# A narrow step of the second-to-last panel joined to the last one, the end of the kernel added in quarters, and a reordered front, in a two-product graph kernel

## The chip, the cores and the metric

The kernel runs on one core of a Trainium2 chip. The metric is device time in microseconds (us), the median of the runs; lower is better. Everything is in 32-bit floats.

## The reference

`x` is 5120 x 64, `adj` is 5120 x 5120 and read once (105 MB). The first 2048 rows are users, the other 3072 items, each with its own weight, diagonal and two scalars.

```
hn = relu(layernorm(x))
e  = par[0]*par[1] * (diag[:,None] * hn @ W) + hn      # users and items apart
h  = adj @ (adj.T @ e)
out = x + (h - mean(h)) * rsqrt(var(h) + 1e-5) * gamma + beta + hn
```

## The kernel before

The 5120 rows lie as 40 tiles of 128 rows. `adj` is cut into ten panels of 512 columns (`W`); a panel has 40 tiles of 128 x 512 and lies in one of two halves of `work`. For each panel p three things happen:

- **The first product.** `add_pairs` (PE, L752; `add_quads` at L731 for panel 0, which is read in two halves of 256 columns) adds the panel's part of v = adj.T @ e, pair of tiles by pair of tiles, into a bank of `rest_sum`.
- **The turning.** As soon as PE has used a pair, VectorE (DVE) turns its 32 x 32 squares in place (`turn`, L533). With the panel complete, `turn_v` (L542, L545, L547) makes `v_t`, and ScalarE (ACT, L446 and L451), GpSimd (POOL, L341) and, in the last panel, also DVE (L621) copy it into `v_rep`, the weights of the second product. ACT's `keep_v` (L436) saves the sums of the first eight pairs in `v_first`.
- **The second product.** `wide_step` (L786, 16 rounds over 32 tiles, into `h_sum`) and `narrow_step` (L805, the other eight tiles, into columns of the `rest_sum` banks, or of `h_sum` for panels 0 and 8) give adj @ v transposed. The wide sums stay in PSUM from panel 1 to panel 8 and are added to `h_acc` by `take_wide` (L556); the narrow ones are added panel by panel by `take_narrow` (L569, L571).

PE runs its program in the order that is written at the end of the file: for p from 2 to 9 it adds the first eight pairs of panel p (`WIDE_AT`), does the narrow and the wide step of p-1, and adds the other twelve pairs. In panel 9 the narrow step of panel 8 stands behind the pairs instead. Then come the last panel's own steps: `half_step(0)` and `half_step(1)` (L839, 16 tiles each, into the four banks of `rest_sum`, called `early`, and of `h_sum`, called `late`), `rest_step` (L850, the eight narrow tiles into `early`), and between them `flip_group` (L905), which turns sums back to rows for the closing layernorm in four groups of eight tiles. `take_part` (L630) adds a half step's sums to `h_acc`, `take_last` (L638) those of the narrow tiles. The last eight tiles are turned and folded with gamma by PE (L930), squared by ACT (L482), summed (L674), rooted (L487), inverted (L681) and added to `xr` row block by row block (L688) in two halves of four tiles, then stored by ACT's queue (L492). The four groups pass through L468, L642, L472, L647, L652 and POOL's L348 and L350 and are stored by SP's queue (L267).

At the front, `x` comes in five chunks of eight tiles. For a chunk c, DVE centers it (L499, L501), ACT squares it (`square`, L365), DVE sums (L506), ACT roots (`root`, L369) and clips (`clip`, L380), PE turns it (`flip_rows`, L710), ACT takes it (`take_turned`, L375), PE multiplies by W (`multiply`, L721), DVE scales the product (`take_product`, L519), and POOL scales the clipped rows (`scale_h`, L304) and adds both into `e` (`add_h`, L310). POOL's L298 scales the diagonals by the two scalars, once for users and once for items. Panel 0's wide step is `first_wide`: its first half needs the eighth turning of panel 0 and the `v_rep` blocks that ACT moves (L421 to L427); it runs between quads 2 and 3 of the panel's second half:

```
            add_quads(1, 0, QUADS_AHEAD)
            first_wide(0, range(AHEAD))
            add_quads(1, QUADS_AHEAD, QUADS)
```

Order across engines is by semaphores alone, written out by hand.

Of the kernel before, what the change touches and what calls it, by code (L numbers as in the profile page):

```python
# [5 lines left out]
F32 = mybir.dt.float32  # L6
# [4 lines left out]
P = 128  # L11
# [10 lines left out]
def build(nc, x, adj, W_u, diag_u, par_u, W_i, diag_i, par_i, ln_gamma, ln_beta, out):  # L22
# [18 lines left out]
    TAKE_FIRST = 12  # L41
# [6 lines left out]
    QUADS_AHEAD = 3  # L48
# [3 lines left out]
    with ExitStack() as ctx:  # L52
        def sb(name, shape, dt=F32):
            return ctx.enter_context(nc.sbuf_tensor(name, shape, dt))

        def bank(name):
            return ctx.enter_context(nc.psum_tensor(name, [P, 512], F32))
# [47 lines left out]
        h_sum = [bank(f"h_sum{g}") for g in range(G)]  # L105
# [67 lines left out]
        last_taken = sem("last_taken")  # L173
        fin_flipped = sem("fin_flipped")
# [57 lines left out]
        def _(sp):  # L232
# [30 lines left out]
            for m in range(TAIL):  # L263
                sp.wait_ge(y_ready, m + 1)
                for h in range(2):
                    first = group_tile(m, h)
                    sp.dma_start(tiles_of(out_users, out_items, first, 4), xr[:, first:first + 4, :]).then_inc(stored, 16)  # L267
            sp.wait_ge(stored, 16 * (2 * TAIL + 2))

        @block.gpsimd  # L270
        def _(pool):
# [25 lines left out]
            for kind, part in ((0, slice(0, TU)), (1, slice(TU, T))):  # L297
# [21 lines left out]

            for c in range(CHUNKS):  # L320
                scale_h(c)
                add_h(c)
# [21 lines left out]
            for m in range(TAIL):  # L344
# [5 lines left out]
                nc.gpsimd.tensor_tensor(rows, rows, z.rearrange("p (k h) d -> p k h d", h=2), ALU.add).then_inc(y_ready, 1)  # L350

        @block.scalar
        def _(act):
# [40 lines left out]
            square(2)  # L394
            take_turned(2)
            root(1)
            clip(1)
            square(3)
            root(2)
            take_turned(3)  # L400
            clip(2)
            square(4)
            root(3)
            clip(3)
            take_turned(4)
            root(4)
            clip(4)
# [81 lines left out]
            for half in range(2):  # L489
                first = 2 * WIDE + NARROW // 2 * half  # L490
                act.wait_ge(last_ready, NARROW // 2 * half + NARROW // 2)
                act.dma_start(tiles_of(out_users, out_items, first, NARROW // 2),  # L492
                              xr[:, first:first + NARROW // 2, :]).then_inc(stored, 16)

        @block.vector
        def _(dve):
# [61 lines left out]
            def take_narrow(p):  # L558
# [3 lines left out]
                if 0 < p < PANELS - 2:  # L562
                    dve.wait_ge(v_kept, p)
# [58 lines left out]
            turn(last_p, TAKE_AT, PAIRS)  # L622
            take_narrow(last_p - 1)

            def take_part(banks, part, first, count):
                dve.wait_ge(last_done, part + 1)
                for g in range(G):
                    rows = h_acc[:, first:first + count, g, :]
                    sums = banks[g][:, 0:count * SQ].rearrange("p (t r) -> p t r", r=SQ)
                    nc.vector.tensor_tensor(rows, sums, rows, ALU.add).then_inc(h_taken, 1)  # L630


            def take_last(half):
                dve.wait_ge(last_done, 3)
                first, end = NARROW // 2 * half, NARROW // 2 * half + NARROW // 2
# [21 lines left out]
            dve.wait_ge(narrow_taken, G * last_p)  # L657
            take_part(early, 0, 0, HALF)
            fin_sum(0, 1)
            fin_sum(1, 2)  # L660
            fin_scale(0)
            fin_scale(1)
            take_part(late, 1, HALF, HALF)
            fin_sum(2, 3)
            fin_sum(3, 4)
            fin_scale(2)
            take_last(0)
            take_last(1)
            fin_scale(3)

# [12 lines left out]
            def last_rows(half):  # L683
                dve.wait_ge(fin_rstd, TAIL + half + 1)
                for k in range(NARROW // 2):
                    t = NARROW // 2 * half + k
                    row = xr[:, 2 * WIDE + t, :]
                    nc.vector.scalar_tensor_tensor(row, last_bank[half][:, P * k + D:P * k + P], fin[:, 2, TAIL, t:t + 1], row,  # L688
                                                   ALU.mult, ALU.add).then_inc(last_ready, 1)
# [4 lines left out]
            last_rows(0)  # L694
            last_inverse(1)
            last_rows(1)

        @block.tensor
        def _(pe):
# [119 lines left out]
            def wide_step(p):  # L819
# [5 lines left out]
                for j in range(BLOCKS):  # L825
                    for g in range(G):
                        last = wide_sums(p, g, j, j == 0, j == BLOCKS - 1)
                last.then_inc(wide_done, 1)
# [16 lines left out]
            def rest_step(banks, blocks):  # L845
                for k in blocks:
                    for g in range(G):
                        for h in range(2):
                            j = BLOCKS // 2 * h + k
                            last = nc.tensor.matmul(  # L850
                                banks[g][D * h:D * h + D, 0:NARROW * SQ].rearrange("d (t r) -> d t r", r=SQ),
                                block_of(last_p, g, j), rows_of(last_p, 2 * WIDE, NARROW, g, j),
                                start=k == 0, stop=k == BLOCKS // 2 - 1)
# [100 lines left out]
```

## Time and profile before

| what | value |
|---|---|
| median of 3 runs | 382.07 us (381.95 to 382.17) |
| profiled execution, its own time | 382.05 us |
| its span | 380.2 us |
| PE, DVE, ACT, POOL busy, share of the span | 97%, 75%, 18%, 14% |
| matmuls | 5802 |
| read from HBM | 106.29 MB, 283 GB/s over the span |
| granted TensorE clock, mean | 0.997 |

The profiled execution's time is 1.8 us more than its span: what lies around the program. A 32-bit matmul is two instructions in the trace, so `x128` there is 64 in the program. A row gives start, duration, engine, line, operation and tiles, and in brackets the idle time before it and what ended it. DVE's durations overlap a little: the next instruction's start is shown before the last one's end.

### The profile page before, as it was taken

To read this page: it belongs to the slowest core of one execution; us is meant where nothing else is said; L and a number is where in the kernel's file an instruction comes from. 1 tells how busy PE (TensorE), PEld (TensorE's weight loads), DVE (VectorE), ACT (ScalarE), POOL (GpSimd) and SP (SyncE) were. 2 spreads that over 40 slices of the span, in tenths; PEclk is the share of its full clock that TensorE was granted. 3 is DMA by queue.
4 is the path that set the end of the run, shared out by engine and by line. 5 is a ranking of instruction groups with operands and counts; after the bars stand their busy time and mean duration, and the time that the engine had idled before them with its cause. 6 is when DMAs were issued, how large, how long until landed. Compare 5 with 4: busy or idle time off the path is not lost.

```text
span 380.2 us, 12554 instructions
## 1 busy us (share of the span) xinstructions
PE 369.2 (97%) x5802; PEld 222.6 (59%) x5802; DVE 284.1 (75%) x336; ACT 69.4 (18%) x177; POOL 54.9 (14%) x87
## 2 busy tenths in 40 slices
PE   8989999999999999999999999999999999999993
PEld 5644456676665466456645654674566456456982
DVE  6998979794699099639936990996399269849756
ACT  5620320500050005002300500050022005001121
POOL 6749400100010001001000100010010001001055
PEclk9999999999999999999999999999999999999998
DMA  8999999969795898789597958988795989920012
GB/s 243 351 344 351 386 386 387 383 215 386 278 387 173 320 359 307 270 276 390 187 388 281 388 181 308 366 296 278 280 391 176 393 279 386 382 102 2 5 45 97
DMA packets 60868, 108.40 MB, mean 285 GB/s; under 512 B 2544, under 2 KB 14064, under 8 KB 60816
## 3 DMA queue, kind: packets, MB, share of 16 engines
q1 hardware_dynamic: 59952, 107.22, 79.5%
q8 instruction: 45, 0.74, 0.8%
q10 hardware_dynamic: 736, 0.32, 0.3%
q0 software_dynamic: 128, 0.07, 0.1%
q14 instruction: 7, 0.06, 0.0%
HBM read 106.29 MB, written 1.31 MB: 283 GB/s over the span
## 4 chain that ended last, share of the span: by engine, by line
PE 87%; SPq 5%; DVE 4%; DMA 2%; issue 0%; ACT 0%; DVEq 0%
PE rest_sum L752 39%; PE h_sum L786 33%; PE rest_sum L805 7%; SPq L238 4%; DMA work<-adj_dram 2%; DVE work L533 2%; PE rest_sum L731 2%; PE rest_sum L839 2%; PE h_sum L839 2%; PE h_sum L805 1%; SPq L234 1%; PE rest_sum L850 0%; DVE xr L688 0%; DVE h_acc L569 0%; DVE fin L642 0%
## 5 line engine op out<-in xcount | busy, mean ns | idle before, releaser
L533 DVE STREAM_TRANSPOSE work<-work 128x1024 f32<-128x1024 f32 x200 | 227.4, 1205 | 69.3 <-PE rest_sum L752 67.7
L752 PE MATMUL rest_sum<-work,e 128*64 128x256 f32 x1440 | 157.6, 380 | 0.0
L752 PEld LDWEIGHTS rest_sum<-work,e 128*64 128x64 f32 x1440 | 102.6, 137 | 58.2 <-issue 7.7
L786 PE MATMUL h_sum<-work,v_rep 32*64 32x512 f32 x2304 | 127.0, 588 | 0.0
L786 PEld LDWEIGHTS h_sum<-work,v_rep 32*64 32x64 f32 x2304 | 54.6, 132 | 65.7 <-issue 59.7
L446 ACT COPY v_rep<-v_t 32x256 f32<-32x256 f32 x68 | 27.4, 403 | 215.6 <-DVE v_t L547 199.0
L341 POOL COPY v_rep<-v_t 32x256 f32<-32x256 f32 x36 | 14.4, 399 | 295.4 <-DVE v_t L547 266.2
L805 PE MATMUL rest_sum<-work,v_rep 32*64 32x256 f32 x896 | 26.0, 377 | 0.2 <-DVE work L533 0.2
L805 PEld LDWEIGHTS rest_sum<-work,v_rep 32*64 32x64 f32 x896 | 20.1, 131 | 5.6 <-DVE work L533 3.0
L731 PE MATMUL rest_sum<-work,e 128*64 128x256 f32 x160 | 19.0, 384 | 0.9 <-DMA work<-adj_dram 0.9
L731 PEld LDWEIGHTS rest_sum<-work,e 128*64 128x64 f32 x160 | 10.7, 136 | 8.0 <-DMA work<-adj_dram 2.0
L451 ACT COPY v_rep<-v_t 32x256 f32<-32x256 f32 x36 | 14.5, 403 | 0.5
L436 ACT COPY v_first<-rest_sum 128x256 f32<-128x256 f32 x8 | 3.0, 372 | 38.6 <-issue 37.6
L571 DVE TENSOR_TENSOR h_acc<-rest_sum,h_acc 128x256 f32<-128x256 f32 x28 | 9.6, 401 | 0.0
L805 PE MATMUL h_sum<-work,v_rep 32*64 32x256 f32 x256 | 7.4, 377 | 0.0
L839 PE MATMUL h_sum<-work,v_rep 32*64 32x256 f32 x256 | 7.4, 376 | 0.0
L556 DVE TENSOR_TENSOR h_acc<-h_sum,h_acc 128x512 f32<-128x512 f32 x4 | 2.5, 682 | 6.5 <-PE h_sum L786 6.5
L348 POOL TENSOR_TENSOR work<-work,gamma 128x512 f32<-128x512 f32 x4 | 5.1, 1271 | 15.2 <-DVE work L652 15.2
L839 PE MATMUL rest_sum<-work,v_rep 32*64 32x256 f32 x256 | 7.2, 376 | 0.1
L314 POOL TENSOR_TENSOR xr<-xr,h_acc 128x512 f32<-128x512 f32 x5 | 6.4, 1275 | 5.3 <-DMA beta<-L_gnn_ln_beta_dram 5.3
L839 PEld LDWEIGHTS rest_sum<-work,v_rep 32*64 32x64 f32 x256 | 6.7, 132 | 0.6 <-DVE v_rep L621 0.5
L805 PEld LDWEIGHTS h_sum<-work,v_rep 32*64 32x64 f32 x256 | 5.7, 131 | 1.5 <-issue 0.8
(93 smaller groups left out, 149.6 us busy)
## 6 DMA issues: line engine op xcount, KB each, us to landing
work<-adj_dram SPq DMA_DIRECT2D x90, 1024.0 KB, 11.3
work<-adj_dram SPq DMA_DIRECT2D x20, 512.0 KB, 8.9
xr<-x_dram SPq DMA_DIRECT2D x5, 256.0 KB, 4.7
out_dram<-xr SPq DMA_DIRECT2D x8, 128.0 KB, 1.9
out_dram<-xr ACTq DMA_DIRECT2D x2, 128.0 KB, 1.8
gamma<-L_gnn_ln_gamma_dram POOLq DMA_DIRECT2D x1, 32.0 KB, 5.7
beta<-L_gnn_ln_beta_dram POOLq DMA_DIRECT2D x1, 32.0 KB, 5.8
w_two<-L_gnn_W_u_dram ACTq DMA_DIRECT2D x1, 16.0 KB, 3.6
```

The lines of the kernel that those rows point to most:

```text
L238: sp.dma_start(halves[:, s, 4 * q:4 * q + 4, :], tiles_of(adj_users, adj_items, 4 * q, 4)[:, :, W // 2 * s:W // 2 * s + W // 2]).then_inc( ...
L314: nc.gpsimd.tensor_tensor(xr[:, chunk(c), :], xr[:, chunk(c), :], hv[:, chunk(c), :], ALU.add).then_inc(xr_step, 1)
L341: nc.gpsimd.tensor_copy(rows, blocks).then_inc(v_pooled, 1)
L446: last = nc.scalar.copy(rows, blocks)
L451: last = nc.scalar.copy(rows, blocks)
L533: nc.vector.transpose(pair, pair).then_inc(pair_turned, 1)
L571: nc.vector.tensor_tensor(rows, sums, rows, ALU.add).then_inc(narrow_taken, 1)
L731: last = nc.tensor.matmul(v_sum[s][part:part + D, 0:W // 2], e[:, t, :], halves[:, s, t, :], start=t < 2, stop=t >= T - 2)
L752: last = nc.tensor.matmul(part[D * h:D * h + D], e[:, t, :], work[:, p % 2, t, W // 2 * h:W // 2 * h + W // 2], start=t in (0, 2 * split), ...
L786: last = nc.tensor.matmul(h_sum[g][D * h:D * h + D, 0:WIDE * SQ].rearrange("d (b t r) -> d b t r", b=2, r=SQ), block_of(p, g, j), wide_row ...
L805: last = nc.tensor.matmul(rest_sums(p, g)[D * h:D * h + D].rearrange("d (t r) -> d t r", r=SQ), block_of(p, g, j), rows_of(p, 2 * WIDE, NA ...
L839: last = nc.tensor.matmul(banks[g][D * h:D * h + D, 0:HALF * SQ].rearrange("d (t r) -> d t r", r=SQ), block_of(last_p, g, j), rows_of(last ...
```

## The change

- **Last two panels.** PE's narrow step of panel 8 is no longer a step of its own. `rest_step` takes the panel as an argument: blocks of panel 8 open the sums in `early`, blocks of panel 9 go on in the same banks and close them. The narrow tiles of panel 8 need no `take_narrow`. In place of that step, behind the last pairs, stand the last five rounds (`BEHIND`) of panel 8's wide step. DVE turns 16 pairs of panel 9 in a row; `take_wide` goes behind all twenty, and PE waits for it before `half_step(1)`.
- **The end.** `take_group` adds the two halves' sums in two instructions each over four banks (the `h_sum` banks are now one tensor, `wide_sum`), `take_last` adds the last tiles in four parts of two tiles. Both `fin_scale` of the second half come before it. The last tiles' rows are scaled in one instruction a half (`last_scale`); POOL adds the first half to `xr` and SP stores it, DVE adds the second half and ACT stores it.
- **The front.** The two scalars are spread before PE's second `flip_rows`; POOL scales the items' diagonal behind chunk 0's `scale_h`; ACT does `take_turned` ahead of the chunk before's `root` and `clip`, and `clip(0)` ahead of `take_turned(1)`; PE's `multiply(4)` stands one quad earlier. `QUADS_AHEAD` is 2, not 3. `TAKE_FIRST` is 14, not 12: DVE turns 14 pairs of panel 1 before `turn_v`.

```diff
-    TAKE_FIRST = 12
+    TAKE_FIRST = 14
+
+    BEHIND = 5
...
-    QUADS_AHEAD = 3
+    QUADS_AHEAD = 2
...
-            if p in (0, PANELS - 2):
+            if p == 0:
                 return h_sum[g][:, 0:NARROW * SQ]
...
+            sp.wait_ge(last_added, 1)
+            sp.dma_start(tiles_of(out_users, out_items, 2 * WIDE, NARROW // 2),
+                         xr[:, 2 * WIDE:2 * WIDE + NARROW // 2, :]).then_inc(stored, 16)
...
+            scale_diag(0)
             for c in range(CHUNKS):
                 scale_h(c)
+                if c == 0:
+                    scale_diag(1)
                 add_h(c)
...
+            rows = xr[:, 2 * WIDE:2 * WIDE + NARROW // 2, :]
+            pool.wait_ge(last_scaled, 1)
+            nc.gpsimd.tensor_tensor(rows, rows, fin_z[:, TAIL, 0:NARROW // 2 * D].rearrange("p (a d) -> p a d", d=D),
+                                    ALU.add).then_inc(last_added, 1)
...
-            square(1)
             act.wait_ge(par_spread, 1)
             nc.scalar.copy(par[:].rearrange("p k n -> p (k n)"), spare[1][:, 0:4]).then_inc(par_ready, 1)
+            square(1)
             root(0)
+            clip(0)
             take_turned(1)
-            clip(0)
...
+            for c in range(2, CHUNKS):
+                square(c)
+                take_turned(c)
+                root(c - 1)
+                clip(c - 1)
+            root(CHUNKS - 1)
+            clip(CHUNKS - 1)
...
-            turn(last_p, 0, WIDE_AT)
-            take_wide(last_p - 1)
-            turn(last_p, WIDE_AT, TAKE_AT)
+            turn(last_p, 0, WIDE)
             turn_v(last_p)
...
-            turn(last_p, TAKE_AT, PAIRS)
-            take_narrow(last_p - 1)
...
+            turn(last_p, WIDE, PAIRS)
+            take_wide(last_p - 1)
...
+            def last_scale(half):
                 dve.wait_ge(fin_rstd, TAIL + half + 1)
...
+                nc.vector.tensor_tensor(fin_z[:, TAIL, D * part.start:D * part.stop].rearrange("p (k d) -> p k d", d=D),
+                                        last_bank[half][:].rearrange("p (k a d) -> p k a d", a=2, d=D)[:, :, 1],
+                                        over_d(fin[:, 2, TAIL, part]), ALU.mult).then_inc(last_scaled, 1)
...
-            add_quads(0, 2, 4)
+            add_quads(0, 2, 3)
             multiply(4)
+            add_quads(0, 3, 4)
...
-                wide_step(p - 1)
+                    wide_step(p - 1, range(BLOCKS)).then_inc(wide_done, 1)
+                else:
+                    wide_step(p - 1, range(BLOCKS - BEHIND))
                 add_pairs(p, WIDE_AT, PAIRS, WIDE_AT)
-            pe.wait_ge(wide_taken, 2 * G)
-            narrow_step(last_p - 1)
+            wide_step(last_p - 1, range(BLOCKS - BEHIND, BLOCKS)).then_inc(wide_done, 1)
...
-            rest_step(early, range(4))
-            pe.wait_ge(h_taken, 2 * G)
+            rest_step(last_p - 1, range(4))
+            pe.wait_ge(h_taken, 4)
             flip_group(2)
             flip_group(3)
-            rest_step(early, range(4, BLOCKS // 2)).then_inc(last_done, 1)
+            rest_step(last_p - 1, range(4, BLOCKS // 2))
+            pe.wait_ge(pair_turned, PAIRS * PANELS)
+            rest_step(last_p, range(BLOCKS // 2)).then_inc(last_done, 1)
```

PE's order from the last wide step on, before (`rest_sum<-work,e` are the pairs, `v_rep` the weights of the second product, `ident` the turning back, `fold` the last tiles):

```order
L786 MATMUL h_sum<-work,v_rep 64x512 x128
L752 MATMUL rest_sum<-work,e 64x256 x48
L805 MATMUL h_sum<-work,v_rep 64x256 x64
L839 MATMUL rest_sum<-work,v_rep 64x256 x128
L839 MATMUL h_sum<-work,v_rep 64x256 x32
L905 MATMUL rest_sum<-ident,h_acc 128x128 x8
L839 MATMUL h_sum<-work,v_rep 64x256 x96
L850 MATMUL rest_sum<-work,v_rep 64x256 x32
L905 MATMUL h_sum<-ident,h_acc 128x128 x8
L850 MATMUL rest_sum<-work,v_rep 64x256 x32
L930 MATMUL h_sum<-fold,h_acc 128x128 x8
```

and of the change:

```order
L792 MATMUL wide_sum<-work,v_rep 64x512 x88
L758 MATMUL rest_sum<-work,e 64x256 x48
L792 MATMUL wide_sum<-work,v_rep 64x512 x40
L845 MATMUL rest_sum<-work,v_rep 64x256 x128
L845 MATMUL wide_sum<-work,v_rep 64x256 x32
L913 MATMUL rest_sum<-ident,h_acc 128x128 x8
L845 MATMUL wide_sum<-work,v_rep 64x256 x96
L856 MATMUL rest_sum<-work,v_rep 64x256 x32
L913 MATMUL wide_sum<-ident,h_acc 128x128 x8
L856 MATMUL rest_sum<-work,v_rep 64x256 x96
L940 MATMUL wide_sum<-fold,h_acc 128x128 x8
```

The 64 narrow matmuls of panel 8 have left their place behind the pairs, where 40 wide ones (five rounds) now stand, and are among the 128 of `rest_step`, 96 of which lie behind the second turning back.

DVE's order in the same place, before:

```order
L533 STREAM_TRANSPOSE work<-work 128x1024 x12
L556 TENSOR_TENSOR h_acc<-h_sum,h_acc 128x16x32 x4
L533 STREAM_TRANSPOSE work<-work 128x1024 x8
L545 TENSOR_TENSOR v_t<-rest_sum,v_first 128x256
L547 STREAM_TRANSPOSE v_t<-v_t 128x256
L621 COPY v_rep<-v_t 32x8x32 x4
L533 STREAM_TRANSPOSE work<-work 128x1024 x4
L571 TENSOR_TENSOR h_acc<-h_sum,h_acc 128x8x32 x4
L630 TENSOR_TENSOR h_acc<-rest_sum,h_acc 128x8x32 x4
```

and of the change:

```order
L539 STREAM_TRANSPOSE work<-work 128x1024 x20
L551 TENSOR_TENSOR v_t<-rest_sum,v_first 128x256
L553 STREAM_TRANSPOSE v_t<-v_t 128x256
L625 COPY v_rep<-v_t 32x8x32 x4
L539 STREAM_TRANSPOSE work<-work 128x1024 x4
L562 TENSOR_TENSOR h_acc<-wide_sum,h_acc 128x16x32 x4
L635 TENSOR_TENSOR h_acc<-rest_sum,h_acc 128x4x4x32 x2
```

The four wide adds (`take_wide`) have moved from ahead of eight turnings to behind the last four, and the narrow adds of panel 8 are gone (four of the twenty turnings in the first row belong to panel 8).

DVE's last instructions in the change:

```order
L657 TENSOR_TENSOR work<-wide_sum,fin 128x512
L643 TENSOR_TENSOR h_acc<-rest_sum,h_acc 128x4x2x32 x4
L676 TENSOR_REDUCE fin<-work 128x4
L683 RECIPROCAL fin<-fin 128x4
L676 TENSOR_REDUCE fin<-work 128x4
L689 TENSOR_TENSOR work<-wide_sum,fin 128x256
L683 RECIPROCAL fin<-fin 128x4
L689 TENSOR_TENSOR work<-wide_sum,fin 128x256
L702 TENSOR_TENSOR xr<-xr,work 128x256
```

The last tiles come in four adds with nothing of the fourth group between them; behind each reciprocal stands one scaling where four row adds stood, and one add of four tiles closes.

## Rows read from the trace of the kernel before

**Rows 1.** The page: the chain that ended last by engine, and a group of DVE adds

```profile
PE 87%; SPq 5%; DVE 4%; DMA 2%; issue 0%; ACT 0%; DVEq 0%
...
L571 DVE TENSOR_TENSOR h_acc<-rest_sum,h_acc 128x256 f32<-128x256 f32 x28 | 9.6, 401 | 0.0
```

**Rows 2.** The chain of waits: start, duration, what; panel 0 and the last two panels

```profile
34.88 6.20 PE rest_sum L731 x56
...
323.45 13.92 PE h_sum L786 x256
337.37 10.51 PE rest_sum L752 x96
347.88 3.64 PE h_sum L805 x128
...
351.61 7.17 PE rest_sum L839 x256
```

**Rows 3.** Timeline of the front: last product, turnings of panel 0, third quad

```profile
19.05 0.69 DVE L519 TENSOR_TENSOR e<-h_sum,gain 128x512 f32<-128x512 f32 x1 [0.57 <-PE h_sum L721]
19.66 14.75 DVE L533 STREAM_TRANSPOSE work<-work 128x1024 f32<-128x1024 f32 x13
...
28.46 1.08 PE L731 MATMUL rest_sum<-work,e 128*64 128x256 f32 x8 [0.67 <-DMA work<-adj_dram]
```

**Rows 4.** Timeline of the front: POOL's diagonals, and a DVE instruction beside POOL's

```profile
7.48 1.11 POOL L298 TENSOR_SCALAR diag<-diag,par 128x16 f32<-128x16 f32 x2 [2.42 <-DMA diag<-L_gnn_diag_i_dram]
...
9.75 1.27 POOL L310 TENSOR_TENSOR e<-e,h_acc 128x512 f32<-128x512 f32 x1
...
10.56 1.01 DVE L501 SCALAR_TENSOR_TENSOR h_acc<-stat,xr 128x512 f32<-128x512 f32 x1
```

**Rows 5.** Two lines' own views: nanoseconds of one, least, median and most

```profile
L298 POOL TENSOR_SCALAR diag<-diag,par x2: 351/558/764, 7.5 to 8.2; 128x16 f32<-128x16 f32 x1, 128x24 f32<-128x24 f32 x1
...
L501 DVE SCALAR_TENSOR_TENSOR h_acc<-stat,xr x5: 691/693/1009, 4.1 to 13.8; 128x512 f32<-128x512 f32 x5
```

**Rows 6.** Timeline of panel 1

```profile
52.50 13.64 DVE L533 STREAM_TRANSPOSE work<-work 128x1024 f32<-128x1024 f32 x12 [1.97 <-PE rest_sum L752]
...
69.27 4.58 DVE L533 STREAM_TRANSPOSE work<-work 128x1024 f32<-128x1024 f32 x4
...
72.42 7.13 PE L752 MATMUL rest_sum<-work,e 128*64 128x256 f32 x64
...
79.74 3.71 PE L805 MATMUL rest_sum<-work,v_rep 32*64 32x256 f32 x128 [0.19 <-DVE work L533]
```

**Rows 7.** Timeline of DVE in the last panel

```profile
337.48 2.48 DVE L556 TENSOR_TENSOR h_acc<-h_sum,h_acc 128x512 f32<-128x512 f32 x4 [6.47 <-PE h_sum L786]
339.88 9.12 DVE L533 STREAM_TRANSPOSE work<-work 128x1024 f32<-128x1024 f32 x8
...
349.82 1.61 DVE L621 COPY v_rep<-v_t 32x256 f32<-32x256 f32 x4
```

**Rows 8.** Stretch by stretch: busy of PE, PEld, DVE, ACT, POOL, clock, DMA, GB/s

```profile
337.40:348.00 10.60, 10.60 (x104) 6.90 (x112) 10.53 (x12) 0.00 (x0) 0.00 (x0) 1.00 0.01 2
```

**Rows 9.** Timeline of the end

```profile
369.67 1.98 PE L850 MATMUL rest_sum<-work,v_rep 32*64 32x256 f32 x64
...
372.82 2.02 PE L930 MATMUL h_sum<-fold,h_acc 128*128 128x128 f32 x16 [1.17 <-DVE h_acc L638]
...
373.99 0.38 ACT L482 ACTIVATE work<-h_sum 128x256 f32<-128x256 f32 x1 [2.41 <-PE h_sum L930]
...
375.91 0.30 ACT L487 ACTIVATE fin<-fin,eps 128x4 f32<-128x4 f32 x1 [0.48 <-DVE fin L674]
...
376.56 0.17 DVE L681 RECIPROCAL fin<-fin 128x4 f32<-128x4 f32 x1
...
376.76 0.86 DVE L688 SCALAR_TENSOR_TENSOR xr<-h_sum,fin,xr 128x64 f32<-128x64 f32 x4
...
377.74 0.47 SPq L267 DMA_DIRECT2D out_dram<-xr  x1
```

More of the change, by code:

```diff
@@ L104, in build @@
         v_sum = [rest_sum[:, b, :] for b in range(2)]
[L105 removed]
+        wide_sum = ctx.enter_context(nc.psum_tensor("wide_sum", [P, G, 512], F32))
+        h_sum = [wide_sum[:, g, :] for g in range(G)]
         spare = [rest_sum[:, 2 + b, :] for b in range(2)]
@@ L488, in _ @@
                                      scale=1.0 / D).then_inc(fin_std, 1)
[L489 to L493, printed above, removed]
+            first = 2 * WIDE + NARROW // 2
+            act.wait_ge(last_ready, 1)
+            act.dma_start(tiles_of(out_users, out_items, first, NARROW // 2),
+                          xr[:, first:first + NARROW // 2, :]).then_inc(stored, 16)
         @block.vector
@@ L621, in _, with take_group, take_last @@
                     nc.vector.tensor_copy(rows, blocks).then_inc(v_shared, 1)
-            turn(last_p, TAKE_AT, PAIRS)
-            take_narrow(last_p - 1)
[L625 to L633, printed above, removed]
+            turn(last_p, WIDE, PAIRS)
+            take_wide(last_p - 1)
+            def take_group(m):
+                dve.wait_ge(last_done, m // 2 + 1)
+                banks = rest_sum if m < 2 else wide_sum
+                rows = h_acc[:, 4 * m:4 * m + 4, :, :].rearrange("p t g r -> p g t r")
+                sums = banks[:, :, P * (m % 2):P * (m % 2) + P].rearrange("p g (t r) -> p g t r", r=SQ)
+                nc.vector.tensor_tensor(rows, sums, rows, ALU.add).then_inc(h_taken, 1)
+            def take_last(q):
                 dve.wait_ge(last_done, 3)
-                first, end = NARROW // 2 * half, NARROW // 2 * half + NARROW // 2
+                first, end = 2 * q, 2 * q + 2
                 rows = h_acc[:, WIDE + first:WIDE + end, :, :].rearrange("p t g r -> p g t r")
@@ L656, in _ @@
             dve.wait_ge(wide_taken, 2 * G)
[L657 to L669, printed above, removed]
+            dve.wait_ge(narrow_taken, G * (last_p - 1))
+            for b in range(2):
+                take_group(2 * b)
+                take_group(2 * b + 1)
+                fin_sum(2 * b, 2 * b + 1)
+                fin_sum(2 * b + 1, 2 * b + 2)
+                fin_scale(2 * b)
+                fin_scale(2 * b + 1)
+            for q in range(4):
+                take_last(q)
             def last_sum(half):
@@ L681, in last_inverse @@
                 nc.vector.reciprocal(fin[:, 2, TAIL, part], fin[:, 1, TAIL, part]).then_inc(fin_rstd, 1)
-            def last_rows(half):
+            def last_scale(half):
                 dve.wait_ge(fin_rstd, TAIL + half + 1)
[L685 to L689, printed above, removed]
+                part = slice(NARROW // 2 * half, NARROW // 2 * half + NARROW // 2)
+                nc.vector.tensor_tensor(fin_z[:, TAIL, D * part.start:D * part.stop].rearrange("p (k d) -> p k d", d=D),
+                                        last_bank[half][:].rearrange("p (k a d) -> p k a d", a=2, d=D)[:, :, 1],
+                                        over_d(fin[:, 2, TAIL, part]), ALU.mult).then_inc(last_scaled, 1)
             last_sum(0)
@@ L824, in wide_step @@
                     pe.wait_ge(narrow_taken, G)
-                for j in range(BLOCKS):
+                for j in blocks:
                     for g in range(G):
                         last = wide_sums(p, g, j, j == 0, j == BLOCKS - 1)
-                last.then_inc(wide_done, 1)
+                return last
             def half_step(b, banks, blocks):
@@ L843, in half_step, with rest_step @@
                 return last
-            def rest_step(banks, blocks):
+            def rest_step(p, blocks):
                 for k in blocks:
```

60 lines of the change are left out of this document (26 added, 34 removed).

## The prediction

> **What bounds the kernel now.** I read the page's chain first, then the chain in order of time, then the timelines of the places that the change touches. The chain is 87% PE [rows 1], and from the second panel on PE's pieces follow each other with almost nothing between. So an edit counts only where PE waits, or where PE is not on the chain: the front up to about 41 us, one spot in panel 1, a sliver in the last panel, and the end after PE's last narrow matmul. The number of matmuls is the same before and after, so PE's own work is taken as unchanged: the 3.64 us of panel 8's narrow step [rows 2] are moved, not saved.
>
> **Front.** PE finishes two quads of panel 0's second half at 27.79 and waits 0.67 us for the third one's transfer, starts it at 28.46 and ends it at 29.54 [rows 3]; six wide rounds run to 34.88, and seven quads of 0.886 us each to 41.08 [rows 2]. With `QUADS_AHEAD` 2 the rounds start after two quads, and that transfer is needed six rounds later. What ends the wait then is the eighth turning of panel 0. Thirteen turnings take 14.75 us from 19.66 [rows 3]: one takes 1.20 and the next follows 1.13 later, so the eighth ends at 19.66 + 7 x 1.13 + 1.20 = 28.77. They start behind the last `take_product`, which waited 0.57 us for PE's `multiply(4)` [rows 3]. ACT's new order and the earlier `multiply(4)` put that product well ahead of its need, so the turnings start 0.53 us earlier (0.57 less a hand-over of 0.04) and the eighth ends at 28.24. PE starts the rounds at 28.3, ends them at 33.6, and eight quads more (7.09) end at 40.7 instead of 41.08: **0.35 us gained**. Bounds: if the turnings do not come earlier, rounds start at 28.81 and the same sum gives 41.24, a loss of 0.16; if nothing at all made PE wait at 27.79, the sum gives 40.2, a gain of 0.85. I take 0.35, since DVE's own queue has no other gap there that the edits close.
>
> The other front edits I cost at nothing. The scalars reach POOL no sooner, as POOL's first diagonal waits for the diagonal's transfer until 7.48 [rows 4]. The items' diagonal moves behind `scale_h(0)`; of the pair's 1.11 us [rows 4] one instruction takes 0.76 and one 0.35, the second of the two by their starts at 7.5 and 8.2 [rows 5], and 0.35 fits in the time that the earlier `scale_h(0)` leaves before `add_h(0)` at 9.75 [rows 4]. That is the cover; without it `add_h(0)` is late, and DVE with it, for this reason: `center_rows(3)`'s second instruction took 1.01 us where its normal duration is 0.69 [rows 4, 5], as it was started during POOL's `add_h(0)`, and ended 0.55 us after that one's end (11.57 against 11.02).
>
> **Panel 1.** DVE turns 12 pairs until 66.14 and then idles, turns v at 68.90, turns four more pairs, takes the narrow sums and turns four again; PE waits 0.19 us for them at 79.74 [rows 6]. With 14 pairs ahead, two of the turnings (2.3 us) go into the idle time, which is long enough (66.14 + 2.3 = 68.4). After v the order is two turnings until 71.6, the narrow sums when PE's step ends at 72.4 [rows 6], 1.4 us for them, and four turnings of 4.6: 78.5, over a microsecond before PE needs them. **0.19 us gained**; at worst nothing.
>
> **Last two panels.** Panel 8's wide step takes 13.92 us for 16 rounds, 0.87 each [rows 2]. Eleven end at 333.02, the twelve pairs (10.51) at 343.53 instead of 347.88, five rounds more (4.35) at 347.88. In the meantime DVE turns eight pairs in 9.12 [rows 7], from 333.9 when pair 8 is added, until 343.0, makes v_t (0.9, from the end of the turnings at 349.0 to the copies at 349.82) by 344.45 and copies it until 346.1 [rows 7]. So `half_step(0)` starts at 347.88, with 1.8 us to spare; before, it started 0.09 us after the narrow step's end at 351.52, with DVE's copies the last to come [rows 2, 7]. **0.09 us gained**. The last pairs are used 4.4 us earlier, and their transfers are done by then: from 337.4 on the DMA engines move 2 GB/s [rows 8].
>
> What the change adds is a wait of PE for `take_wide` before `half_step(1)`. Behind the copies DVE has four turnings (4.6, to 350.7) and the wide adds of 2.48 [rows 7]: 353.2. `half_step(0)` runs to 347.88 + 7.17 = 355.05 [rows 2], so 1.8 us are spare. The narrow adds of panel 8 were beside PE and their loss is worth nothing. From there PE does the same work in another order and ends its last narrow matmul at 371.65 - 0.09 = 371.56 [rows 9]; `fin_scale` of groups 2 and 3 and POOL's work on them now lie 3.6 us earlier, under `rest_step`.
>
> **The end.** Before, DVE was still in `fin_scale(2)` when PE ended; PE's fold had to wait 1.17 for the first of two adds and started at 372.82, and ACT's square at 373.99, 2.34 us after PE's end [rows 9]. In the change DVE is idle: a hand-over of 0.15, then 128 x 256 adds of 0.40 [rows 1], one each 0.34; PE starts 0.13 behind the first one, at 372.23, and each pair of tiles takes about 0.5 there (16 instructions in 2.02 [rows 9]). The second add ends at 372.45, before PE wants it. The first half is folded at 373.37 and ACT squares from **373.39**, 0.60 sooner. Four adds of 256 cost DVE more than two of 512, since each pays its start again, but only the first is waited for.
>
> From the first square, the second half's root starts 1.92 later and takes 0.30 [rows 9]. Before, DVE was then busy with four row adds; its reciprocal came at 376.56 and the second four rows ended at 377.62 [rows 9]. Now one scaling of 0.40 lies there and is over when the root is: reciprocal and hand-over 0.24, scaling 0.40, a hand-over of 0.04, an add of 0.40 end at 373.39 + 3.30 = 376.69, and ACT issues the last store at 376.73. POOL's half add starts at about 375.7, lasts half of the 1.27 that 512 columns take [rows 4], and SP issues its store at 376.4. Before, the last store was SP's at 377.74, as the fourth group was late too [rows 9]; its data go much earlier now. Between last store and end of span I leave all as it is. So the end comes 1.01 earlier, 0.09 of it counted above: **0.92 us gained**. Bounds: 0.5, if only half of the shortened chain survives hand-overs; 1.2, if the final add and its hand-over hide.
>
> **Sum.** 382.05 (the profiled execution, 0.02 under the median) - 0.35 - 0.19 - 0.09 - 0.92 = **380.5**. With a front gain of 0.6 and an end gain of 1.1 it is 380.0 or 380.1; with both at their low ends, about 381.4.
>
> One rule bears against the end. DVE's closing add has both inputs in SBUF, and POOL adds its half beside it. Row and rule agree in kind: an instruction of this form was held until after POOL's end [rows 4, 5]. The Trainium skill, SBUF — State Buffer, section "SBUF: two separate sides", says that the port pair which the two engines share is an exclusive lock, held for the whole instruction, and that the other engine fully blocks. By the durations above POOL ends at 376.35, as DVE's add becomes ready, so rule and row leave the sum at 380.5; were POOL slower, they would give the second rival.
>
> **Rivals.**
> 1. *The front gives nothing.* The moved small POOL instruction takes 0.76 [rows 5] instead of 0.35, `add_h(0)` and then DVE slip by 0.4, and the turnings start hardly earlier. For it: the hold of rows 4. Against it: the POOL idle before the chunks that follow. Then the front costs or gives about 0.1: **381.0**. Chance 0.15.
> 2. *POOL's half add holds DVE's.* If its 256 columns take the 1.27 us of 512 [rows 4], it ends at 376.97 and DVE's add 0.26 later (of 0.40, 0.14 are past when the hold begins, as 0.69 - 0.55 was): 377.23, 0.54 late, **381.0**. Against it: POOL's durations grow with the columns. Chance 0.10.
> 3. *The change does not do what it says:* front and end are bound by things that I have not seen (a transfer of panel 0, the stores' landing), and only panel 1 and the sliver remain, less a hand-over: **381.8**. Chance 0.09.
> 4. *Slower: `half_step(1)` waits for `take_wide`.* The place is DVE's queue after panel 9's v. It decides from 1.8 us of lateness on; to be over 0.2% slower than before it must be late by 1.8 + 1.55 + 0.8 = 4.1 us, as if eight turnings, not four, stood ahead of it (4.5 us more, which gives **383.2**). Nothing in rows 7 makes DVE so late, unless pairs of panel 9 are turned late because the step ahead has no gap left. Chance 0.04.
>
> The forecast itself has 0.62. A difference of 0.2% (0.76 us) is about what a measurement of this kernel can tell from no change. Forecast and rivals 1 and 2 are faster by more than that: 0.87; rival 3 is the same, 0.09; rival 4 slower, 0.04. The range from 380.0 to 381.4 holds the forecast's own spread and rivals 1 and 2, 0.87, less some for unseen sizes.
>
> **What would show it.** Right: turnings of panel 0 start near 19.1; the first wide round near 28.3 with DVE as its releaser and no wait for DMA; no PE wait for DVE in panel 1; PE passes from wide rounds to `half_step(0)` without a gap, and DVE's wide adds end about 1.8 us before `half_step(1)`; the fold starts 0.7 behind PE's last narrow matmul; the last store is issued 5.2 after that matmul, where it was 6.1. Wrong: the rounds still start after 28.7; PE idle before `half_step(1)`; DVE's closing add over 0.6 us long; an end where SP's or POOL's queue is last.

## The result, and the profile after

The changed kernel takes 380.01 us (median of 5 runs, 379.62 to 380.68), the one before 382.07 (5 runs, 381.67 to 383.22). The ratio is 0.9944, with a 95% interval from 0.9924 to 0.9964. That is 2.1 us less, where 1.55 had been forecast, and 379.9 by the ratio, just under the range's low end of 380.0. The profiled execution took 379.62, span 377.8, against 382.05 and 380.2.

The page of the change shows the chain by engine and by line; PE has grown from 87% [rows 1] to 92%:

```profile
PE 92%; SPq 3%; DMA 3%; DVE 1%; ACT 0%; issue 0%
PE rest_sum L758 42%; PE wide_sum L792 33%; PE rest_sum L811 7%; DMA work<-adj_dram 3%; PE rest_sum L737 3%; SPq L240 3%; PE rest_sum L856 2%; PE wide_sum L845 2%; PE rest_sum L845 2%; PE wide_sum L811 1%; SPq L236 1%; PE rest_sum L777 0%; PE wide_sum L940 0%; PE rest_sum L913 0%; PE wide_sum L913 0%
```

The next rows are the chain of the change in order of time (start, duration, what) for the front and panel 1. The wide rounds begin at 28.18 behind two quads, and panel 1's narrow step at 79.04 follows its pairs with no piece of DVE between:

```profile
28.18 5.41 PE wide_sum L792 x96
33.59 7.06 PE rest_sum L737 x64
40.65 1.04 PE wide_sum L792 x16
...
50.92 17.42 PE rest_sum L758 x160
68.34 3.64 PE wide_sum L811 x128
71.98 7.06 PE rest_sum L758 x64
79.04 3.64 PE rest_sum L811 x128
82.68 13.73 PE wide_sum L792 x256
```

The same view of the last two panels, to be read beside [rows 2]:

```profile
322.57 9.63 PE wide_sum L792 x176
332.20 10.51 PE rest_sum L758 x96
342.71 4.48 PE wide_sum L792 x80
347.18 6.91 PE rest_sum L845 x256
354.09 1.73 PE wide_sum L845 x64
...
365.08 5.45 PE rest_sum L856 x192
```

DVE's rows of the change in the last panels, its copies of v and the wide adds (`take_wide`):

```profile
343.69 1.61 DVE L625 COPY v_rep<-v_t 32x256 f32<-32x256 f32 x4
...
349.88 2.45 DVE L562 TENSOR_TENSOR h_acc<-wide_sum,h_acc 128x512 f32<-128x512 f32 x4
```

The timeline of the change's end, to be read beside [rows 9]:

```profile
370.55 1.41 DVE L643 TENSOR_TENSOR h_acc<-rest_sum,h_acc 128x256 f32<-128x256 f32 x4 [2.30 <-PE rest_sum L856]
...
371.12 2.02 PE L940 MATMUL wide_sum<-fold,h_acc 128*128 128x128 f32 x16 [0.68 <-DVE h_acc L643]
...
372.29 0.38 ACT L489 ACTIVATE work<-wide_sum 128x256 f32<-128x256 f32 x1 [5.37 <-PE wide_sum L940]
...
374.59 0.72 POOL L363 TENSOR_TENSOR xr<-xr,work 128x256 f32<-128x256 f32 x1 [1.90 <-DVE work L689]
374.75 0.42 DVE L689 TENSOR_TENSOR work<-wide_sum,fin 128x256 f32<-128x256 f32 x1
375.21 0.42 DVE L702 TENSOR_TENSOR xr<-xr,work 128x256 f32<-128x256 f32 x1
375.33 0.33 SPq L271 DMA_DIRECT2D out_dram<-xr  x1
375.66 0.36 ACTq L498 DMA_DIRECT2D out_dram<-xr  x1
```

The two profiled executions lie 2.43 us apart. The table gives the places as differences of rows, 2.42 in all (in the last one the spans are taken to two decimals, 380.24 and 377.82):

| place | before | after | gain | forecast |
|---|---|---|---|---|
| start of panel 1's pairs | 51.44 | 50.92 | 0.52 | 0.35 |
| from there to the end of panel 1's wide step | 45.85 | 45.49 | 0.36 | 0.19 |
| last wide step's start to the end of PE's last narrow matmul | 48.20 | 47.87 | 0.33 | 0.09 |
| from there to the issue of the last store | 6.09 | 5.22 | 0.87 | 0.92 |
| last store's issue to the end of the span | 2.50 | 2.16 | 0.34 | 0 |

The end of PE's last narrow matmul is read in both from the timeline, as the fold's start less the idle time before it: 372.82 - 1.17 = 371.65 and 371.12 - 0.68 = 370.44. (The chain gives 370.53 for the second. The expectation of e1 takes that beside the 371.65, and so has 0.24 and 0.96 where the table has 0.33 and 0.87; its 0.36 at the very end takes the second span as 377.8.) From the end of panel 1's wide step to the start of the last one both executions take 226.16 us. The question was which of the five are the change's and which the execution's.

### The profile page after: what moved, and what is told of

It is laid out like the page before. It is cut to its first block, busy times and chain, and to the rows that moved or that the text cites. A ratio compares the mean times of both kernels' runs of the same rounds, so it can differ in the third digit from the quotient of the medians.

```text
span 377.8 us, 12541 instructions
## 1 busy us (share of the span) xinstructions
PE 369.3 (98%) x5802; PEld 219.4 (58%) x5802; DVE 282.5 (75%) x325; ACT 69.5 (18%) x177; POOL 55.3 (15%) x88
## 4 chain that ended last, share of the span: by engine, by line
PE 92%; SPq 3%; DMA 3%; DVE 1%; ACT 0%; issue 0%
PE rest_sum L758 42%; PE wide_sum L792 33%; PE rest_sum L811 7%; DMA work<-adj_dram 3%; PE rest_sum L737 3%; SPq L240 3%; PE rest_sum L856 2%; PE wide_sum L845 2%; PE rest_sum L845 2%; PE wide_sum L811 1%; SPq L236 1%; PE rest_sum L777 0%; PE wide_sum L940 0%; PE rest_sum L913 0%; PE wide_sum L913 0%
## 5 line engine op out<-in xcount | busy, mean ns | idle before, releaser
L792 PE MATMUL wide_sum<-work,v_rep 32*64 32x512 f32 x2304 | 127.0, 588 | 0.0
L792 PEld LDWEIGHTS wide_sum<-work,v_rep 32*64 32x64 f32 x2304 | 51.2, 132 | 68.7 <-issue 65.9
L811 PE MATMUL rest_sum<-work,v_rep 32*64 32x256 f32 x896 | 26.0, 377 | 0.0
L811 PEld LDWEIGHTS rest_sum<-work,v_rep 32*64 32x64 f32 x896 | 20.0, 131 | 5.4 <-DVE work L539 2.3
L737 PE MATMUL rest_sum<-work,e 128*64 128x256 f32 x160 | 19.1, 385 | 0.9 <-DMA work<-adj_dram 0.7
L856 PE MATMUL rest_sum<-work,v_rep 32*64 32x256 f32 x256 | 7.5, 376 | 0.0
L845 PE MATMUL wide_sum<-work,v_rep 32*64 32x256 f32 x256 | 7.4, 376 | 0.0
L845 PE MATMUL rest_sum<-work,v_rep 32*64 32x256 f32 x256 | 7.1, 374 | 0.0
L845 PEld LDWEIGHTS rest_sum<-work,v_rep 32*64 32x64 f32 x256 | 6.0, 131 | 1.3 <-issue 0.5
L856 PEld LDWEIGHTS rest_sum<-work,v_rep 32*64 32x64 f32 x256 | 6.0, 131 | 0.9 <-issue 0.2
L845 PEld LDWEIGHTS wide_sum<-work,v_rep 32*64 32x64 f32 x256 | 5.9, 131 | 1.0 <-issue 0.2
```

The lines of the kernel that those rows point to most:

```text
L737: last = nc.tensor.matmul(v_sum[s][part:part + D, 0:W // 2], e[:, t, :], halves[:, s, t, :], start=t < 2, stop=t >= T - 2)
L792: last = nc.tensor.matmul(h_sum[g][D * h:D * h + D, 0:WIDE * SQ].rearrange("d (b t r) -> d b t r", b=2, r=SQ), block_of(p, g, j), wide_row ...
L811: last = nc.tensor.matmul(rest_sums(p, g)[D * h:D * h + D].rearrange("d (t r) -> d t r", r=SQ), block_of(p, g, j), rows_of(p, 2 * WIDE, NA ...
L845: last = nc.tensor.matmul(banks[g][D * h:D * h + D, 0:HALF * SQ].rearrange("d (t r) -> d t r", r=SQ), block_of(last_p, g, j), rows_of(last ...
L856: last = nc.tensor.matmul(early[g][D * h:D * h + D, 0:NARROW * SQ].rearrange("d (t r) -> d t r", r=SQ), block_of(p, g, j), rows_of(p, 2 * ...
```

## The experiments

Times of one kernel differ by about 1 us from one execution to the next, so each run is also read from one profile by two marks: when the last wide step starts (all that lies ahead of it), and how long it is from there to the end of the span (the last two panels and the end).

| run | ratio, 95% interval | start of last wide step | from there to the end |
|---|---|---|---|
| before | 1 | 323.45 | 56.8 |
| change | 0.9944 (0.9924 to 0.9964) | 322.57 | 55.2 |
| e1, change again | 0.9948 (0.9935 to 0.9962) | 323.37 | 55.1 |
| e2, front only | 0.9996 (0.9985 to 1.0006) | 323.15 | 56.8 |
| e3, two quads only | 1.0011 (1.0001 to 1.0020) | 324.49 | 56.9 |
| e4, middle only | 0.9975 (0.9962 to 0.9988) | 323.57 | 55.7 |
| e5, 12 pairs | 0.9958 (0.9941 to 0.9975) | 322.67 | 55.2 |
| e6, old end | 0.9964 (0.9950 to 0.9977) | 322.99 | 55.9 |
| e7, stores together | 0.9963 (0.9950 to 0.9975) | 323.88 | 55.7 |
| e8, three quads | 0.9950 (0.9932 to 0.9969) | 322.85 | 55.3 |
| e10, none behind | 1.0068 (1.0047 to 1.0088) | 323.10 | 59.7 |
| e11, no front | 0.9955 (0.9943 to 0.9968) | 323.74 | 55.4 |

The second mark repeats within 0.25 for like kernels (change, e1, e5, e8, e11; ends from spans of one decimal). The first moves by 1.3 us between profiles whose kernels are alike ahead of it (322.57, 323.37, 322.99, 323.88, 323.10). That spread arises in the front and panel 1: from the end of panel 1's wide step to the start of the last one it is 226.15 to 226.30 in every one of the thirteen profiles.

**e1, the change again.** No edit.

> The changed kernel as it is, once more. Ledger theory: each of five places gains what the first profile of the change shows (front 0.52, panel 1 0.36 with PE's restart, last two panels 0.24, end up to the last store 0.96, last store to end of span 0.36; 2.44 in all), so span 377.6 to 378.2 and time 379.5 to 380.1, ratio 0.993 to 0.995. Rival, spread theory: the parts are worth what was forecast (0.35, 0.19, 0.09, 0.92, 0) and the first timing was a lucky one: time about 380.5, ratio 0.996, and the last store to the end of the span takes 2.5 us, not 2.14.

380.23 us, ratio 0.9948. Panel 1 again 45.49; the last store at 376.35 is 2.1 ahead of the span's end at 378.5; panel 1's pairs start at 51.72, not at 50.92. PE's last narrow matmul ends at 371.12, 47.75 behind the last wide step's start. So four of the five gains repeat (0.36, 0.45, 0.86, 0.35), and the front's is not seen again: here the rounds wait for DVE's eighth turning and start at 28.92.

```profile
20.99 7.89 DVE work L539 x7
...
28.92 5.41 PE wide_sum L792 x96
...
51.72 17.42 PE rest_sum L758 x160
```

The rival's 0.996 lies in the interval too, but the 2.5 us that it wanted behind the last store are not there.

**e2, the front only.** The kernel before with all front edits; of these:

```diff
-    QUADS_AHEAD = 3
+    QUADS_AHEAD = 2
...
+            for c in range(2, CHUNKS):
+                square(c)
+                take_turned(c)
+                root(c - 1)
+                clip(c - 1)
...
-            add_quads(0, 2, 4)
+            add_quads(0, 2, 3)
             multiply(4)
+            add_quads(0, 3, 4)
```

> The kernel before with the front edits alone (order of scalars, ScalarE, diagonals, multiply(4), two quads ahead); 12 pairs before turn_v. Ledger theory: panel 1's first pairs start at 50.9 instead of 51.4, PE still waits 0.19 for VectorE at its second narrow step, all behind it 0.5 earlier: 381.5. Forecast: 0.35 earlier, 381.7. Rival, other places move with it: over 0.7.

It is 0.15 us faster, between 0.6 faster and 0.2 slower. So neither 0.5 nor 0.35 is shown or excluded; a gain over 0.7 is excluded. Panel 1's pairs started at 51.13 and PE then waited 0.19 for DVE as before.

**e3, two quads only.**

```diff
-    QUADS_AHEAD = 3
+    QUADS_AHEAD = 2
```

> The kernel before with two quads instead of three ahead of the first wide rounds, and nothing else. By the working of the forecast the rounds then start when the eighth turning of panel 0 is done, 28.8, and the eight quads behind end at 41.24 instead of 41.08: 0.1 to 0.2 slower, 382.2. Rival, the transfer wait is all that counted: rounds start at 27.8 and the end comes 0.6 to 0.8 earlier, 381.3.

It is 0.4 us slower (0.04 to 0.8). The waiting is where the working had put it: DVE, not the transfer, lets the rounds start. They start 0.7 later than the 28.8 of the working, as DVE's first turning itself began at 20.36 in this execution, not at 19.66. The timeline of e3:

```profile
26.04 1.95 PE L731 MATMUL rest_sum<-work,e 128*64 128x256 f32 x16
29.53 0.69 PE L786 MATMUL h_sum<-work,v_rep 32*64 32x512 f32 x8 [1.55 <-DVE work L533]
```

Two quads without the new order is a loss; the rival falls.

**e4, the middle only**: the new order of the last two panels with the old front, 12 pairs and the old end. Of its edits, PE's:

```diff
-            pe.wait_ge(wide_taken, 2 * G)
-            narrow_step(last_p - 1)
+            wide_step(last_p - 1, range(BLOCKS - BEHIND, BLOCKS)).then_inc(wide_done, 1)
...
-            rest_step(early, range(4, BLOCKS // 2)).then_inc(last_done, 1)
+            rest_step(last_p - 1, range(4, BLOCKS // 2))
+            pe.wait_ge(pair_turned, PAIRS * PANELS)
+            rest_step(last_p, range(BLOCKS // 2)).then_inc(last_done, 1)
```

> The change's order of the last two panels alone (five wide rounds behind the pairs, narrow blocks of panel 8 joined to the last rest step, take_group in two instructions, both fin_scale ahead of take_last), with the old front, 12 pairs, and the old end (two take_last, four row adds a half, both stores by ScalarE's queue). Ledger theory: PE's last narrow matmul 0.24 earlier; the first take_last starts at once, so the first square comes 2.1 behind that matmul, not 2.34; the last store is ScalarE's, about 5.7 behind it where SyncE's was 6.1; and with the fourth group's stores long gone the end is 2.1 behind the last store, not 2.5: 381.0 in all. Rival, the stores' landing does not depend on that: 381.4.

It is 0.96 us faster (0.5 to 1.5), as expected; 1.0 by the second mark. The last store has 2.1 us to the span's end of 379.3, with the old end's code:

```profile
377.20 0.35 ACTq L495 DMA_DIRECT2D out_dram<-xr  x1
```

So the 0.34 belongs to the fourth group's stores, which are gone by then.

**e5, 12 pairs in panel 1.**

```diff
-    TAKE_FIRST = 14
+    TAKE_FIRST = 12
```

> The change with 12 pairs, not 14, ahead of turn_v in panel 1. Ledger theory: PE waits 0.19 for VectorE ahead of panel 1's narrow step and then needs 0.18 more for the narrow and the wide step than without the wait (3.71 and 13.84 to 13.85 instead of 3.64 and 13.73), as in every run with 12 pairs so far: from the start of panel 1's pairs to the start of the next panel's second batch of pairs 45.85 instead of 45.49; 0.36 slower than the change, about 380.5. Rival, the forecast: the wait's own 0.19 only, the two steps keep 3.64 and 13.73.

380.4 us, ratio 0.9958: 0.4 slower than e1 by the ratios, with intervals that overlap. Its profile does not show what was expected. The chain in order of time, then the timeline of PE:

```profile
77.19 1.95 PE rest_sum L758 x16
79.13 3.64 PE rest_sum L811 x128
82.77 13.74 PE wide_sum L792 x256
```

```profile
77.19 1.95 PE L758 MATMUL rest_sum<-work,e 128*64 128x256 f32 x16 [0.20 <-DMA work<-adj_dram]
79.06 3.71 PE L811 MATMUL rest_sum<-work,v_rep 32*64 32x256 f32 x128
```

Here panel 1's pairs had started at 50.32 (50.85 in the change's timeline), PE met the transfer of a later group of panel 2's tiles and waited 0.20 for it, and DVE was in time. The expected wait is absent, so this run does not price it. The other profiles do: from panel 1's pairs to the end of its wide step it is 45.85, 45.87, 45.80 and 45.97 with 12 pairs (before, e2, e4, e3) and 45.49, 45.49 and 45.48 with 14 (change, e1, e11). In e5, which has 12 pairs and no wait here, the two steps take 3.64 and 13.74, so it is the wait and not the number of pairs that lengthens them. Of the 0.36, 0.19 is the wait. The rest are the two steps behind it, 3.71 and 13.84 against 3.64 and 13.73. The 0.07 of the narrow step is overlap: the timeline above gives that step 3.71 here too, but starts it 0.07 before the pairs' end, and behind a wait there is nothing to overlap with. For the other 0.11 no row gives a cause; the granted clock is 1.00 in all of it.

**e6, the old end.** The change with two `take_last`, four row adds a half and both stores by ACT's queue:

```diff
-            for q in range(4):
-                take_last(q)
+            take_last(0)
+            take_last(1)
...
-            last_scale(0)
+            last_rows(0)
             last_inverse(1)
-            last_scale(1)
+            last_rows(1)
```

> The change with the end before: two take_last, four row adds a half, both stores by ScalarE's queue; front, panel 1 and the last two panels as changed. By the parts: first fold 0.83 behind PE's last narrow matmul instead of 0.6, last store 5.7 behind it instead of 5.15, last store to end of span 2.1 as in the change. So 0.5 to 0.6 slower than the change, about 380.7. Rival, the new end is worth nothing by itself and only the fourth group's earlier leave counts: as the change, 380.1.

380.75 us, 0.6 slower than e1 by the ratios, whose intervals overlap, and 0.7 by the second mark. The new end is worth 0.6 to 0.7 by itself, the new middle the other 0.9 to 1.0 of the 1.6.

**e7, the last two stores at one time.**

```diff
             sp.wait_ge(last_added, 1)
+            sp.wait_ge(last_ready, 1)
```

> The change with SyncE's store of the first half held until the second half is ready, so that both queues issue their last 128 KB at the same time, as SyncE and ScalarE did before. Backlog theory (stores that are issued within 0.4 us of each other queue for the DMA engines): last issue to end of span 2.3 to 2.5 instead of 2.14, so 0.2 to 0.35 slower. Rival (the 2.5 of before belongs to a store from SyncE's queue that follows another one on that queue): 2.14 to 2.2, no change.

380.83 us, 0.6 slower than e1 by the ratios, whose intervals overlap, and 0.5 by the second mark. The span ends at 379.6, 2.6 behind the later of the two issues:

```profile
376.96 0.39 ACTq L499 DMA_DIRECT2D out_dram<-xr  x1
377.00 0.33 SPq L272 DMA_DIRECT2D out_dram<-xr  x1
```

The change has 0.33 between its two stores and 2.16 behind the last. With e4 this settles the fifth place: stores issued together cost about 0.4 at the very end, and the rival, that it depends on two stores of SP's queue, falls. Before, three were issued within 0.4 us; its timeline shows two of them, the third is the 377.74 of [rows 9]:

```profile
377.36 0.33 SPq L267 DMA_DIRECT2D out_dram<-xr  x1
...
377.65 0.38 ACTq L492 DMA_DIRECT2D out_dram<-xr  x1
```

**e8, three quads.**

```diff
-    QUADS_AHEAD = 2
+    QUADS_AHEAD = 3
```

> The change with three quads ahead of the first wide rounds. PE then waits for the third quad's transfer again (starts it at 28.4 to 28.7), rounds start at 29.5 to 29.8, whatever VectorE does; seven quads behind. Panel 1's pairs start at 51.4 to 51.6. Against the change's two profiles (50.92, 51.72; mean 51.3) 0.1 to 0.3 later: 380.3. Rival, the transfers are that late only by chance and the reordered front alone gives all: as the change.

Ratio 0.9950 against 0.9948: as the change. In its profile the third quad did wait for its transfer (28.17), and panel 1's pairs started at 51.06. The expected 0.1 to 0.3 cannot be told from nothing.

**e9, POOL kept busy.**

```diff
             pool.wait_ge(last_scaled, 1)
+            nc.gpsimd.tensor_tensor(fin_z[:, 0, :], fin_z[:, 0, :], fin_z[:, 1, :], ALU.add)
```

> The change with one extra POOL add of 512 columns on scratch data ahead of POOL's add of the first half; it changes no output. It measures the hold. Hold theory: the extra add starts at about 2.3 us behind ScalarE's first square of the last tiles and takes 1.27, VectorE's closing add becomes ready 0.65 after its start, is held until POOL's extra add has ended and ends 0.26 to 0.3 behind that: it lasts about 0.9 instead of 0.42, and POOL's own half add cannot start before it is over. Rival, the two engines do not hold each other at this size: the closing add keeps 0.42.

This is one execution (381.22 us), read for this place alone. In the timeline of e9, POOL's L363 is the extra add, POOL's L364 the half add, and DVE's L703 the closing add:

```profile
375.15 1.26 POOL L363 TENSOR_TENSOR work<-work 128x512 f32<-128x512 f32 x1 [1.88 <-DVE work L690]
375.31 0.42 DVE L690 TENSOR_TENSOR work<-wide_sum,fin 128x256 f32<-128x256 f32 x1
375.77 0.92 DVE L703 TENSOR_TENSOR xr<-xr,work 128x256 f32<-128x256 f32 x1
376.37 0.91 POOL L364 TENSOR_TENSOR xr<-xr,work 128x256 f32<-128x256 f32 x1
```

The closing add ends at 376.69, 0.28 behind the extra add's end at 376.41, as the hold said (the hold: DVE waits until POOL's instruction has ended). The expectation also said that POOL's half add could not start before the closing add was over; by its row it starts at 376.37, 0.32 before that, and takes 0.91 instead of 0.72. L690, with one input in PSUM, ran beside the extra add in its usual 0.42. The Trainium skill (SBUF — State Buffer, "SBUF: two separate sides") says that the port pair which the two engines share is an exclusive lock, held for the whole instruction. DVE's two rows agree with that. In the change nothing is held: POOL's half add (374.59 to 375.31) is nearly over when DVE's closing add begins at 375.21, and that one takes 0.42.

**e10, no wide rounds behind the pairs.**

```diff
-    BEHIND = 5
+    BEHIND = 0
...
-            wide_step(last_p - 1, range(BLOCKS - BEHIND, BLOCKS)).then_inc(wide_done, 1)
```

> The change with no wide rounds behind the last pairs: all 16 ahead of them. It takes away what covers the making and copying of v. Cover theory: from the end of the pairs to the start of half_step(0) PE waits what v needs, 2.6 to 2.9 us (VectorE's copies ended 2.6 behind the pairs in the change), and everything behind is later by that: 2.6 to 2.9 slower than the change, 382.8 to 383.1. Rival, the copies are not what half_step(0) waits for: less than 1 us.

384.48 us, 4.6 slower than e1 by the ratios, where 2.6 to 2.9 had been expected. The chain of e10 shows the 2.8 us of waiting for v to be made and copied, but also `half_step(0)` with 8.85 us instead of 6.91:

```profile
350.31 8.85 PE rest_sum L845 x256
```

and e10 stretch by stretch (columns as in [rows 8]; the one behind POOL's is the granted clock):

```profile
337.00:347.00 10.00, 10.00 (x98) 6.68 (x96) 8.91 (x8) 0.00 (x0) 0.00 (x0) 1.00 0.01 2
347.00:350.30 3.30, 0.53 (x6) 0.10 (x3) 2.74 (x8) 1.72 (x5) 1.57 (x4) 1.00 0.00 0
350.30:351.00 0.70, 0.69 (x16) 0.66 (x24) 0.70 (x1) 0.69 (x2) 0.14 (x1) 0.58 0.00 0
351.00:352.00 1.00, 1.00 (x28) 0.86 (x21) 1.00 (x2) 0.81 (x3) 0.00 (x0) 0.50 0.00 0
352.00:353.00 1.00, 1.00 (x32) 0.90 (x24) 1.00 (x2) 0.00 (x0) 0.00 (x0) 0.50 0.06 16
353.00:354.00 1.00, 1.00 (x34) 0.90 (x25) 1.00 (x2) 0.00 (x0) 0.00 (x0) 0.59 0.00 0
354.00:355.00 1.00, 1.00 (x48) 0.99 (x40) 1.00 (x2) 0.00 (x0) 0.00 (x0) 1.00 0.00 0
```

PE had waited 2.78 us; when it resumed, the granted clock fell to 0.50, the 1.2 GHz level, for some 3 us, and 1.94 us more went there. So 2.8 + 1.9 is the price of the missing cover in this execution. The nine runs of e10 fit that: eight have a mean granted clock of 0.990 to 0.995 and took 384.2 to 386.7 us; one has 0.998 and took 382.45, 2.2 more than e1, about the waiting alone.

**e11, the change without its front.** The old orders, three quads, 14 pairs.

```diff
-    QUADS_AHEAD = 2
+    QUADS_AHEAD = 3
...
-            for c in range(2, CHUNKS):
-                square(c)
-                take_turned(c)
-                root(c - 1)
-                clip(c - 1)
...
-            add_quads(0, 2, 3)
+            add_quads(0, 2, 4)
             multiply(4)
-            add_quads(0, 3, 4)
```

> The change with the front of before (three quads ahead, the old orders of ScalarE, POOL and the scalars), 14 pairs in panel 1. Ledger as it stands after eight runs: the front is worth 0.0 to 0.1 on average, since the rounds start on average at 28.7 with two quads and the eight quads behind them end at 41.1, where three quads and the old order ended at 41.1 and 41.3; so time as the change, ratio 0.994 to 0.9955. Forecast: 0.35 slower than the change, ratio 0.9957.

Ratio 0.9955, at the upper end of the ledger's range and next to the forecast's 0.9957, so it does not tell them apart. It is 0.3 us slower than e1, with intervals that overlap. In its profile two quads waited for transfers (0.43 and 0.83), and panel 1's pairs started at 52.10.

## Why the prediction was right and where it failed

**The sum failed in the size of three of its terms.** 1.55 was forecast and 2.1 measured (2.0 in e1). The four places that e1 gives again are worth 1.90 in the first profile: 0.36 in panel 1, 0.33 in the last two panels, 0.87 to the last store and 0.34 behind it. All of them but the third were forecast too small.

- *"Between last store and end of span I leave all as it is."* This is the largest miss, 0.34. Before, three stores of 128 KB went out within 0.4 us and the last was done late; e4 (old code, 2.1 us) and e7 (new code, stores together, 2.6 us) show it from both sides. The text had even named the fourth group's late stores, and priced only their issue.
- *Panel 1, "0.19 us gained".* 0.36. I priced the wait at its own length, but the steps behind a wait of PE took 0.18 more than the same steps without one (0.12 to 0.29 in the four profiles with the wait). Where PE waited for a transfer it is alike: e6 and e9 took 17.97 and 18.24 for panel 1's twenty pairs, with waits of 0.26 and 0.53, where the change took 17.49; e5 took 7.55 for panel 2's first eight, with its wait of 0.20, where the change took 7.13. Each time 0.22 went beyond the wait.
- *The last panels, "0.09".* 0.33 (0.09 to 0.45 in the nine profiles with the new middle, without e10). `half_step(0)` takes 6.91 where it follows without a wait and 7.17 behind the wait of 0.09, while the split wide step cost 0.19 more in two pieces than in one; the other 0.17 lies in the steps behind. It looks like panel 1's case, but here the step ahead differs as well, and no run separates the two.

**The front, 0.35.** Its mechanism was right. DVE's wait of 0.57 for PE's `multiply(4)` is in all four profiles with the old order and in none of the nine with the new one, and e3 shows that two quads alone lose, by DVE's eighth turning. The times were met in the first profile: turnings at 19.01 (forecast 19.1), rounds at 28.18 (28.3), though right behind PE's quads and not released by DVE. They were not met again in every profile: in e1 the rounds waited 1.00 for DVE and started at 28.92, in e7 at 29.39. The size is not shown. e2 gives 0.15 with 0.6 to -0.2, e11 against e1 0.3, e8 nothing for the two quads. The start of the last wide step moves by 1.3 us between like kernels, more than the front's whole gain. What the forecast missed is that transfers can take an early start back: in e5, e6 and e9 PE came early to panels 1 or 2 and waited 0.2 to 0.5 for a group of tiles. The 0.52 of the first profile was in part that execution's, and so luck.

**Last panels and covers.** DVE's copies ended at 345.30 and PE reached `half_step(0)` at 347.18, 1.9 later (forecast 1.8); `take_wide` ended at 352.33, 1.8 ahead of `half_step(1)` at 354.09 (forecast 1.8). The slower rival had no place. e10 shows that the cover behind the pairs is real.

**The end up to the last store.** 0.87 against 0.92: the fold began 0.68 behind the last matmul's end (forecast 0.67), the last store was issued 5.2 behind it (5.2). The rival with POOL's hold exists as a mechanism (e9) and is not met: the half add takes 0.72, not 1.27.

**Open:** what the front is worth by itself (the runs' middle values are 0.15 and 0.3, and nothing is not excluded); why a short wait of PE cost some 0.2 more than its length; and why the 144 matmuls of the second half's rounds took 8.7 us in most profiles and 7.98 in e5, e6 and e9, which no row explains.

## What to carry to other kernels

A wait of PE cost more than its length here: count the steps behind it from rows with and without such a wait, and look at the granted clock when it is microseconds long. At the end, count how many stores leave together; sending one earlier helps even if it isn't the last. A front that is paced by transfers may gain in one profile and little in the median: read it from several executions before pricing it.

## What the runs showed of the hardware that was not expected

- After 2.78 us without a matmul the granted clock was 0.50 for about 3 us, and the 256 matmuls behind it took 8.85 instead of 6.91 us (e10; by the mean clocks probably so in eight of its nine runs). Behind e3's wait of 1.55 us it stayed at 1.00.
- Waits of PE of 0.19 to 0.53 us cost 0.12 to 0.29 us beyond their length, at a granted clock of 1.00 (before, e2, e3 and e4 in panel 1; e5, e6 and e9 at a transfer).
- Three stores of 128 KB within 0.4 us ended the span 2.50 us after the last one's issue, two at the same time 2.6 us, two 0.33 apart 2.16 us.
- A DVE add with two inputs in SBUF ended 0.28 us behind a POOL add that it met, 0.92 long instead of 0.42; one with an input in PSUM was not held (e9).
